# Two transformer layers in one kernel: attention maxima lead by 12 slots, and fills, first loads and gate rows change place

### Which function is being tuned?

```python
ga = (2 * (ga >= 0) - 1) * jnp.maximum(jnp.abs(ga), 0.25)      # gb likewise, in both layers
h = _layernorm(x, axis=-1) * (1 + ca) + sa
x = x + ga * _L0_attn_ref(h, ...)      # gated delta rule: 16 key heads, 32 value heads of 128, chunks
h = _layernorm(x, axis=-1) * (1 + cb) + sb
x = x + gb * _L0_ffn_ref(h, ...)       # shared and routed feed-forward
...                                    # second layer, modulated in the same way
x = x + ga * _L1_attn_ref(h, ...)      # softmax attention, 32 heads of 8, 8 key groups
x = x + gb * _L1_ffn_ref(h, ...)       # 8 experts, the best two
...
scores = jnp.einsum('bhqd,bhkd->bhqk', q, k) / jnp.sqrt(jnp.float32(HD))
probs = jax.nn.softmax(scores, axis=-1)
out = jnp.einsum('bhqk,bhkd->bhqd', probs, v)
```

### What was edited?

LEAD = 12 makes a unit's maxima run 12 slots ahead of its scores, not 16: the body of unit u takes the last 8 maxima of unit u-1 in its first four slots and then 24 of unit u. The turning of the maxima moves from slots 1 and 9 to 5 and 13, and their six splitting steps go in three pairs. The sync engine now issues max1 of unit u-1 and max0 of unit u after the loads of unit u+1 in each body. The delta phase's constant tiles and first weights are filled and loaded in the opening (memsets on GpSimd, copies on VectorE), and its tiles live since then. Layer 1's gate rows leave the opening unbent, by ScalarE copies, and GpSimd bends them in the attention's body 1; the opening's bending of layer 0's rows has one step less.

```diff
+class DeltaTiles:
+    LOADS = 6
...
+    def load(self, sp, A, loaded):
+        src = A["L0_attn_W_qkvz"].rearrange("(k p) n -> p k n", p=P)
+        sp.dma_start(self.w_qkv[:], src[:, :, 0:QKV]).then_inc(loaded, 16)
...
+    def clear(self, pool, sh, cleared):
+        for tile in (sh.raw[:, :, :, 0:3], self.r_blk[:], self.r_inv[:], self.z_pair[:], self.state[:], sh.y[:]):
+            pool.memset(tile, 0.0).then_inc(cleared, 1)
+    def identities(self, dve, sh, set_one):
+        ident = sh.masks[:, 0:P]
+        for l in COMPACT:
+            dve.tensor_copy(self.z_neg[l][:].rearrange("p (m n) -> p m n", m=M), ident.unsqueeze(1).to_broadcast([P, M, P])).then_inc(set_one, 1)
...
 # opening, sync engine
+            sh.delta.load(sp, A, ld_delta)
             sp.wait_ge(mid_sb, 1)
 # opening, vector engine
-                dve.tensor_copy(mag[q][:], gate_ps[n][:]).then_inc(sgn, 1)
-                dve.wait_ge(sgn, 4 * n + 2)
-                dve.scalar_tensor_tensor(mag[q][:], mag[q][:], -1.0, mag[q][:], ALU.mult, ALU.max).then_inc(sgn, 1)
...
+                dve.tensor_scalar(mag[q][:], gate_ps[n][:], -1.0, 0.25, ALU.mult, ALU.max).then_inc(sgn, 1)
+                dve.wait_ge(sgn, 3 * n + 2)
+                dve.tensor_tensor(mag[q][:], mag[q][:], gate_ps[n][:], ALU.max).then_inc(sgn, 1)
...
-            for n in range(4):
+            dve.wait_ge(ld_masks, 16)
+            sh.delta.identities(dve, sh, ones_in)
+            for n in range(2):
                 gate_part(n)
 # opening, scalar engine
+            for n in (2, 3):
+                act.wait_ge(gps, n + 1)
+                act.activation(sh.gate[:].rearrange("p l g b d -> p (l g b d)")[:, n * 512:(n + 1) * 512], gate_ps[n][:], ACT.Copy).then_inc(raw_out, 1)
 # delta phase: first loads on the sync engine, fills on the vector engine
-            weights(0)
-            load_taps(0, 0)
...
-            dve.memset(raw[:, :, :, 0:3], 0.0)
-            dve.memset(state[:], 0.0)
...
-            dve.memset(y[:], 0.0).then_inc(dve_init, 1)
 # attention
+LEAD = 12
+        def lead(u, t):
+            t += 2 * LEAD
+            return (u - 1, t) if t < 2 * SLOTS else (u, t - 2 * SLOTS)
...
 # attention, sync engine, after the loads of unit u + 1
-                if cur:
-                    for h in range(QH):
-                        sp.wait_ge(nmax, (2 * u + h + 1) * 6)
+                for h, v, there in ((1, u - 1, prev), (0, u, cur)):
+                    if there:
+                        sp.wait_ge(nmax, (2 * v + h + 1) * 6)
...
 # attention, tensor engine
-                    if slot == 1 and prev:
-                        turn_max(u - 1, 1, ("max1",))
...
-                    if slot == 9 and cur:
+                    if slot == 5 and prev:
+                        turn_max(u - 1, 1, ("max1",))
...
+                    if slot == 13 and cur:
                         turn_max(u, 0, ("max0",))
 # attention, vector engine
-                    if t in range(2, 8) and prev:
-                        split_max(u - 1, 1, (p - 1) % BUF, t - 2)
+                    if t in range(10, 13) and prev:
+                        for part in (2 * (t - 10), 2 * (t - 10) + 1):
+                            split_max(u - 1, 1, (p - 1) % BUF, part)
...
 # attention, GpSimd
+                if u == 1:
+                    sh.f1.gates(pool, sh)
...
+    def gates(self, pool, sh):
+        raw = sh.gate[:, 1].rearrange("p g b d -> p (g b d)")
+        pool.tensor_scalar(self.sign[:], raw, 0.0, None, ALU.is_ge).then_inc(self.gated, 1)
+        pool.tensor_scalar(self.size[:], raw, 0.25, None, ALU.max).then_inc(self.gated, 1)
...
```

More of the change, by code:

```diff
@@ L58, with __init__ @@
 ATANH = [1.0 / ((2 * k + 1) * 4 ** k) for k in range(SERIES)]
+class DeltaTiles:
+    LOADS = 6
+    def __init__(self, sb):
+        self.w_qkv = sb("w_qkv", [P, KT, QKV])
+        self.w_z = sb("w_z", [P, KT, RATIO * P])
+        self.w_out = sb("w_out", [P, 2, RATIO * DIM])
+        self.norm_w = sb("norm_w_sb", [P, 1])
+        self.taps = [sb(f"taps{j}", [P, 2, 4]) for j in range(2)]
+        self.z_neg = {l: sb(f"z_neg{l}", [P, M * P]) for l in COMPACT}
+        self.r_inv = sb("r_inv", [P, M * P])
+        self.z_pair = sb("z_pair", [P, 2, P])
+        self.r_first = sb("r_first", [P, P])
+        self.r_blk = sb("r_blk", [P, M * P])
+        self.state = sb("state", [P, B, RATIO, P])
+    def load(self, sp, A, loaded):
+        src = A["L0_attn_W_qkvz"].rearrange("(k p) n -> p k n", p=P)
+        sp.dma_start(self.w_qkv[:], src[:, :, 0:QKV]).then_inc(loaded, 16)
+        for j in range(2):
+            sp.dma_start(self.taps[j][:].rearrange("p a b -> p (a b)"), A["conv_w"][:, 8 * j:8 * j + 8]).then_inc(loaded, 16)
+        sp.dma_start(self.w_z[:], src[:, :, QKV:QKV + RATIO * P]).then_inc(loaded, 16)
+        sp.dma_start(self.w_out[:, 0].rearrange("p (r n) -> p r n", r=RATIO),
+                     A["L0_attn_W_out"].rearrange("(h r e) n -> e h r n", e=P, r=RATIO)[:, 0]).then_inc(loaded, 16)
+        sp.dma_start(self.norm_w[:], A["norm_w"]).then_inc(loaded, 16)
+    def clear(self, pool, sh, cleared):
[5 more added lines that the diff above has]
+            dve.tensor_copy(self.z_neg[l][:].rearrange("p (m n) -> p m n", m=M), ident.unsqueeze(1).to_broadcast([P, M, P])).then_inc(set_one, 1)
+        for b in range(NB):
+            rows = slice(SB * b, SB * (b + 1))
+            dve.tensor_copy(self.r_first[rows].rearrange("p (m c) -> p m c", m=M),
+                            ident[rows, rows].unsqueeze(1).to_broadcast([SB, M, SB])).then_inc(set_one, 1)
 def opening_phase(nc, A, sh, sem):
@@ L96, in opening_phase @@
         ld_wmod = [sem(f"op_ldwmod{k}") for k in range(2)]
+        raw_out, ld_delta, cleared, ones_in, scaled_w = (sem("op_" + n) for n in ("rawout", "lddelta", "cleared", "onesin", "scaledw"))
         (c_e, c_s, c_r, consts, near_ps, near, rest_ps, rest, one, gps, sgn, gset) = (
@@ L140, in _ @@
             sp.wait_ge(mid_out, 16)
+            sp.wait_ge(ld_delta, 16 * sh.delta.LOADS)
         @block.vector
@@ L180, in gate_part @@
                 dve.tensor_scalar(sign[q][:], gate_ps[n][:], 0.0, 2.0, ALU.is_ge, ALU.mult).then_inc(sgn, 1)
-                dve.tensor_copy(mag[q][:], gate_ps[n][:]).then_inc(sgn, 1)
-                dve.wait_ge(sgn, 4 * n + 2)
-                dve.scalar_tensor_tensor(mag[q][:], mag[q][:], -1.0, mag[q][:], ALU.mult, ALU.max).then_inc(sgn, 1)
-                dve.wait_ge(sgn, 4 * n + 3)
-                dve.tensor_scalar(mag[q][:], mag[q][:], 0.25, None, ALU.max).then_inc(sgn, 1)
-                dve.wait_ge(sgn, 4 * n + 4)
+                dve.tensor_scalar(mag[q][:], gate_ps[n][:], -1.0, 0.25, ALU.mult, ALU.max).then_inc(sgn, 1)
+                dve.wait_ge(sgn, 3 * n + 2)
+                dve.tensor_tensor(mag[q][:], mag[q][:], gate_ps[n][:], ALU.max).then_inc(sgn, 1)
+                dve.wait_ge(sgn, 3 * n + 3)
                 dve.scalar_tensor_tensor(sh.gate[:].rearrange("p l g b d -> p (l g b d)")[:, n * 512:(n + 1) * 512], sign[q][:], -1.0,
@@ L246, in _ @@
             rest_mods()
+            dve.wait_ge(ld_delta, 16 * sh.delta.LOADS)
+            dve.tensor_scalar(sh.delta.norm_w[:], sh.delta.norm_w[:], float(P) ** 0.5, None, ALU.mult).then_inc(scaled_w, 1)
             dve.wait_ge(cum, 1)
@@ L259, in _ @@
             link(dve.memset(sh.gates[:].rearrange("p (h c) q m -> p h c (q m)", c=CH)[:, :, CH - 1, 16:24], 0.0))
-            dve.wait_ge(gset, 4)
+            dve.wait_ge(gset, 2)
+            dve.wait_ge(scaled_w, 1)
+            dve.wait_ge(ones_in, len(COMPACT) + NB)
         READY = 2 + 3 + 1 + 4 + 1 + (SERIES - 2) + 3
@@ L265, in _ @@
         def _(pool):
+            sh.delta.clear(pool, sh, cleared)
             pool.wait_ge(consts, 5)
@@ L278, in _ @@
                 pool.tensor_tensor(shift[q][:], shift[q][:], rstd[q][:], ALU.mult).then_inc(sft, 1)
+            pool.wait_ge(cleared, 6)
         @block.tensor
@@ L340, in _ @@
             pe.wait_ge(vec, READY)
-            pe.wait_ge(gset, 4)
+            pe.wait_ge(gset, 2)
+            pe.wait_ge(raw_out, 2)
             pe.wait_ge(ld_late, 64)
@@ L408, in delta_phase @@
         raw = sh.raw
[L409 to L412, removed]
+        dt = sh.delta
+        w_qkv, w_z, w_out, norm_w, taps = dt.w_qkv, dt.w_z, dt.w_out, dt.norm_w, dt.taps
+        z_neg, r_inv, z_pair, r_first, r_blk, state = dt.z_neg, dt.r_inv, dt.z_pair, dt.r_first, dt.r_blk, dt.state
         h_in = [sb(f"h_in{p}", [P, KT, B, P]) for p in range(2)]
@@ L415, in delta_phase @@
         gate_end = [sb(f"gate_end{p}", [P, 2, B, RATIO]) for p in range(2)]
-        taps = [sb(f"taps{j}", [P, 2, 4]) for j in range(2)]
         conv = [sb(f"conv{j}", [P, 2, B, 2 * P]) for j in range(2)]
@@ L430, in delta_phase @@
         a_t = [sb(f"a_t{p}", [P, B, RATIO, P]) for p in range(2)]
-        z_neg = {l: sb(f"z_neg{l}", [P, M * P]) for l in COMPACT}
-        r_inv = sb("r_inv", [P, M * P])
-        z_pair = sb("z_pair", [P, 2, P])
```

(105 more changed lines are left out.)

### What does the profiler show before the change?

How to read it: one execution, slowest core, us unless ns; L and a number is a source line. 1 busy time by engine, 2 the same in 40 slices (tenths; PEclk the granted TensorE clock), 3 DMA queues, 4 the chain that set the end, 5 groups by cost and what they waited for, 6 DMA issues and landing times. The chain is left out here.

```text
span 3989.2 us, 93718 instructions
## 1 busy us (share of the span) xinstructions
PE 3820.2 (96%) x29128; PEld 2114.9 (53%) x29128; DVE 3248.4 (81%) x6996; ACT 3046.6 (76%) x9828; POOL 1036.9 (26%) x1653
## 2 busy tenths in 40 slices
PE   6999999999999999999999999998888999998999
PEld 5566666666666666566666666665712222222555
DVE  6888888888888888888888888887678999994332
ACT  3888888888888888888888888887546878787221
POOL 1233333333333333333333333332303000000221
PEclk8999999999999999999999999999979999999999
DMA  2111110111111111110111101110132122220000
GB/s 87 28 33 32 32 38 22 37 32 32 29 31 38 32 31 28 32 38 27 32 32 32 38 22 38 32 32 24 30 72 51 28 29 36 33 28 1 6 6 11
DMA packets 155745, 126.70 MB, mean 32 GB/s; under 512 B 61841, under 2 KB 131921, under 8 KB 155250
## 3 DMA queue, kind: packets, MB, share of 16 engines
q1 hardware_dynamic: 155634, 125.30, 12.9%
HBM read 83.39 MB, written 6.29 MB: 22 GB/s over the span
## 5 line engine op out<-in xcount | busy, mean ns | idle before, releaser
L2004 ACT ACTIVATE probs<-s_ps 128x512 f32<-128x512 f32 x1024 | 555.4, 600 | 200.0 <-PE s_ps L1936 176.2
L2071 DVE TENSOR_REDUCE row_max<-m_ps 128x1 f32<-128x1024 f32 x512 | 606.9, 1215 | 62.1 <-PE m_ps L1926 55.0
L1292 POOL TENSOR_TENSOR gated<-o,z_silu 128x512 f32<-128x512 f32 x128 | 162.3, 1268 | 1605.3 <-DVE o L1162 1591.8
L1055 DVE SCALAR_TENSOR_TENSOR conv<-raw,taps,conv 128x512 f32<-128x512 f32 x768 | 550.0, 744 | 0.0
L593 PE MATMUL bank<-h_res,w_qkv 128*128 (+1 forms) x1024 | 509.1, 620 | 11.5 <-DMA w_qkv<-in_L_attn_W_qkvz 9.1
L1111 DVE COPY_PREDICATED z_neg<-block_masks_sb,bank 128x512 f32<-128x512 int32 x512 | 373.5, 730 | 147.0 <-PE bank L671 137.1
L932 ACT ACTIVATE r_blk<-bank 32x128 f32<-32x128 f32 x1536 | 405.5, 264 | 13.4
L1936 PE MATMUL s_ps<-raw 75*128 75x512 bf16 x1024 | 316.4, 388 | 12.1 <-DMA raw<-max_part 7.9
L768 PE MATMUL bank<-w_out,o_t 128*128 (+1 forms) x1024 | 277.8, 394 | 0.8 <-ACT o_t L981 0.8
L645 PE MATMUL bank<-w_z,h_in 128*128 128x256 f32 x1024 | 278.1, 394 | 0.0
L1952 PE MATMUL pv_ps<-probs,v_unit 128*32 128x512 f32 x2048 | 275.2, 609 | 1.1 <-ACT probs L2004 0.7
(11 more groups left out here) (293 smaller groups left out, 8673.8 us busy)
## 6 DMA issues: line engine op xcount, KB each, us to landing
h_in<-h_res SPq DMA_DIRECT2D x128, 256.0 KB
decay<-gate_sums SPq DMA_DIRECT2D x128, 256.0 KB, 3.4
raw<-qk_rows SPq DMA_DIRECT2D x288, 32.0 KB
w_qkv<-in_L_attn_W_qkvz SPq DMA_DIRECT2D x16, 512.0 KB
q_low<-qk_rows SPq DMA_DIRECT2D x240, 32.0 KB
w_z<-in_L_attn_W_qkvz SPq DMA_DIRECT2D x16, 256.0 KB
w_out<-in_L_attn_W_out SPq DMA_DIRECT2D x16, 256.0 KB
qk_rows<-qk_parts SPq DMA_DIRECT2D x16, 192.0 KB, 2.4
```

What stands on the lines that cost most here:

```text
L1055: dve.scalar_tensor_tensor(conv[j][:, a], src, w, conv[j][:, a], ALU.mult, ALU.add).then_inc(dve_conv, 1)
L2004: act.activation(probs[slot % 2][:, h, :], ring(u, p, ("s", slot, h))[:], ACT.Exp, scale=float(HD) ** -0.5).then_inc(exp, 1)
L2071: dve.tensor_reduce(row_max[hq][:, t % 16:t % 16 + 1], m_ps[t % 2][:], AX.X, ALU.max).then_inc(red, 1)
```

### How fast was the old version?

| what | value |
|---|---|
| time, median of 3 runs | 3986.51 us (3985.92 to 3988.38) |
| profiled execution | 3991.06 us, its span 3989.2 us |
| TensorE busy over the span | 3820.2 us (96%) |
| VectorE busy | 3248.4 us (81%) |
| ScalarE busy | 3046.6 us (76%) |
| reduction of one tile of maxima (x512) | 1215 ns, 606.9 us in all |
| exponential of one tile of scores (x1024) | 600 ns, 555.4 us in all |
| mean granted TensorE clock | 0.978 of full speed |

### Faster or slower?

Change in run time: +0.77%.

| | before | after |
|---|---|---|
| time, median | 3987.45 us (3985.92 to 3988.98, 4 runs) | 4019.24 us (4011.67 to 4019.75, 4 runs) |
| profiled execution, span | 3991.06 us, 3989.2 us | 4011.67 us, 4009.8 us |
| TensorE busy | 3820.2 us | 3820.4 us |

The ratio is 1.0077, with a 95% interval of 1.0062 to 1.0092. The forecast was 3975 us. The profiled execution of the change is its fastest: the traces differ by 20.6 us, the medians by 31.8.

A forecast was written before the change was run, and what follows sets the result against it. It took waits ahead of the delta stage, reductions in the first body and exponentials in the last as bounds. Sum: -10 - 4 - 8 + 8 + 4 = -10 to -12, so 3975 us; range 3955 to 3994.

The forecast's parts named there:

- wait behind the last phase's weights: Attention: the one stall of 7.9 us should move to unit 0's second half and grow by 4 us.
- the hand-over: Maxima to scores in the attention: gets tight; 0.7 us of stall in 12 units behind loads, 8 us lost.
- the chain: Second-half maximum: turned at slot 5's end, wanted 6 to 7 us later; splitting 4.4 us, transfer lands after 1.8 us.
- The term for transfers behind the next unit's loads: Sync engine's queue: a load burst of about 21 us ends as transfers must go; 0.7 us in 12 units, 8 us.
- The opening: Before the attention: 10 us gained at the delta stage's first copy, about 4 us more from vector-engine gate work.
- The further 4 us in the opening: Vector engine: loses two of four gate parts, after a 7.8 us wait, takes eight small copies; about 4 us gained.
- The shorter first body: Attention's first body: 24 maxima alone instead of 32, 8 x 1.215 = 9.7 us gained; net 8 after the last body.
- the last body: Attention's end: takes four slots of maxima at 2.78 us each instead of 2.4, together 1.5 us lost.
- The other side: Attention: queue late by over 2 us in every unit and half, 31 x 1 us or more, about 4000 us; slower 0.19.

### Why was the prediction wrong?

**Main cause.** The maxima come too late for the scores. With a lead of 12 slots a half's maxima are turned (transposed on TensorE) 6.7 us before the scores want them; splitting takes 4.0 us and three transfers 3.0 us, so TensorE, which was 95% busy and sets the pace, waits at nearly every hand-over. A steady half of a body (eight slots) grew from 22.25 to 23.32 us; with each part sent as soon as it is split, and the next unit's loads and the last phase's weights issued behind the transfers that they had held up, but the lead of 12 slots and the pairs kept, it took 22.71 us, and the time fell from 4019.24 to 3990.47 us. So lateness is 0.61 of the 1.07 us by which a half grew. The 28.8 us also hold a wait behind the last phase's weights that the kernel before has too (7.9 us there): issuing these weights behind the transfers, with nothing else altered, gave 9.7 us. The second cause is the bunching of the six splitting steps in three pairs: alone, in a schedule of 16 slots whose steady halves wait for no transfer, it cost 9.8 us (3983.18 to 3992.96), 0.31 us in a half. The other 0.15 us of a half are not explained. With the attention's schedule put back and only the rest of the change kept the kernel took 3983.18 us, so the attention's whole loss is 36.1 us. That a lead of 12 slots gains anything once nothing is late isn't shown: with bunched splitting it took 3990.47 us against 3992.96 with 16 slots, where one wait of 4.9 us for the weights is left.

**The step that failed: the hand-over was charged in one half of 12 units only, at 8 us in all, and put at nothing in every other half.** The forecast had the chain right (turning, splitting of 4.4 us, a landing of 1.8 us, 6 to 7 us until use) and then let it fit. 1.8 us is the landing of one transfer; three follow one another in 1.77 us of issue, and the scores started 2.97 us after the first issue with nothing else ahead on the queue. So the halves that were to be free of stalls took 23.0 us, where they took 22.25 before; this is lateness and bunching together. The term for transfers behind the next unit's loads was about right: the halves with them lie 0.4 us above the 23.0 on average, 12 of them 5 us, where 0.7 us each and 8 in all were forecast.

**What the forecast left out: the price of bunching.** It counted the splitting as time to the transfer, not as time that the vector engine doesn't reduce. There are two buffers of maxima, so TensorE stops when the reductions fall behind: it waited 34 times in 400 us of steady halves for them, 10.8 us, where it had been 18 times and 6.4 us. Nothing of the work grew; it only lay closer together.

**The opening: about three times too large.** 14 us were forecast. The wait of 13.1 us of ScalarE at the start of the delta rule was read as 10 us to be had. It held the end of the opening, the barrier and the first projection as well: after the change 8.5 us of it are left, waiting for the projection, so 4.6 us went. The further 4 us in the opening were not steady: in six traces with the new opening the last fill of the gates began at 67.3 to 71.4 us, against 71.0 before. Timed with the attention's schedule put back, the rest of the change gave 4.2 us (3987.36 to 3983.18), with an interval that just reaches no change.

**The shorter first body: right, and then given back.** 9.7 us were forecast and 9.0 came (37.6 to 28.6 us from the first reduction to the first exponential); the last body cost 0.5 us (20.8 against 20.4 us in its first half) instead of 1.5. But the next bodies took 10.3 us more. The scores now start in a stretch in which TensorE's granted clock is 0.50, 1.2 GHz, and stay in it for 12 us instead of 7. The wait behind the last phase's weights stayed at 6.2 us (7.9 before, growth of 4 us was forecast); putting these weights behind the transfers took 9.7 us off. And GpSimd's products that fold the gate rows into these weights, which had held a cast of the splitting for 1.9 us, held one for 4.7 us. Behind each of these two waits the granted clock was 0.50 again, for 13.7 and 10.2 us, so a half in which TensorE waited 5.5 us took 33.7 us. In a run with each part sent as it is split no cast took more than 0.7 us there, the clock did not fall again and the same half took 24.6 us.

**The other side.** The forecast's strongest way to a loss was a queue late by over 2 us in every half, at 1 us or more in each of 31, about 4000 us. The size of 1 us came about: the steady halves are 1.07 us longer on average. The way did not: a free queue was enough, with waits for transfers of 1.3 us at most in 400 us of steady halves, and bunching did the rest. The range ended at 3994 us, below this case.

**Left open.** The profiled execution is 8 us shorter than the other three of the change, so these 8 us lie in no trace. That the stop in GpSimd's folding varies (4.7, 7.7 and 8.5 us in three traces of kernels with the lead of 12 slots, under 0.7 us in a fourth) could make such steps; this was not tried.

### What carries over to other kernels?

A lead between a producer and its user has to cover the whole chain, from the last input through each step on each engine to the landing of the last of several transfers, with the queue as full as it gets; what a lead saves is paid once, at fill and drain, and what it costs when it is short is paid at every hand-over. When steps on a nearly full engine are drawn together to shorten such a chain, count what that engine doesn't do meanwhile, and how many buffers hide it. A wait shown by the profile is no sum to be had: look at what would release the engine next.

### What did the runs show of the hardware?

A string of GpSimd instructions can hold up a small vector instruction for much longer than one of them takes, but does not always. A cast of 16x128 takes 0.21 us. In the trace of the change one that began during eleven products of GpSimd, one every 0.69 us, took 4.71 us and ended just behind the last of them (2982.53 + 4.71 = 2987.24 us; the string ran from 2979.57 to 2987.16 us). With all transfers brought in time such a cast took 8.5 us, and ended 0.6 us before the string did. With each part sent as soon as it was split three casts fell into the same eleven products and took only 0.45 to 0.64 us. The Trainium skill, page "SBUF — State Buffer", section "SBUF: two separate sides", says that VectorE and GpSimd share a pair of ports under an exclusive lock: a GpSimd instruction, or a VectorE instruction in a two-port mode or with two inputs in SBUF, whichever starts first, has the pair for its whole length, and the other blocks. The short holds in the trace of the change agree: a cast of 0.63 us ended at 2989.44 us, 0.08 us behind the GpSimd instruction that ran when it began. The long ones don't: the cast of 4.71 us outlasted the ends of six products and was let go behind the seventh. What makes a hold short or long no run here shows.

TensorE's clock fell when it stood still in the middle of the attention: the granted clock went to 0.50 (1.2 GHz) during a wait of 6.2 us and again at the end of one of 3.6 us, and stayed there for 13.7 and 10.2 us, most of it after TensorE had begun to work again.

Three transfers of 4 KB landed 1.7 us after issue each, but what waits for all three started 2.97 us after the first issue: one issue takes 0.59 us, so the third began 1.18 us after the first.
